# The spread of the experts' work over the scan's steps: z products weighed 6 instead of 4, output products 12 instead of 8

### What does this kernel compute?

```python
def mamba_mixer(x, ...):                       # B 2, L 2048, d_model 256, d_inner 512, d_state 16
    xp, z = split(x @ in_proj_w.T)
    xc = silu(causal_conv4(xp) + conv_b)
    dt, Bm, Cm = projections of xc             # dt = softplus(...)
    def step(h, ts):                           # the scan, 2048 steps
        h = h * exp(dt_t[..., None] * A) + (dt_t * u_t)[..., None] * B_t[:, None, :]
        return h, einsum('bds,bs->bd', h, C_t)
    y = scan(step) + xc * D
    return (y * silu(z)) @ out_proj_w.T
...
xn = layernorm(x)
s = xn + mamba_mixer(rmsnorm(xn)); s = s + silu(rmsnorm(s) @ mlp_w1.T) @ mlp_w2.T
g = silu(mixture_of_experts(xn))               # 8 experts, top 2, hidden 1024
return x + s * g
```

### What does the change do?

The weight of one z product in the spread goes from 4 to 6 and that of one output product from 8 to 12. Nothing else is edited, and no instruction is added or dropped; the experts' pieces move between steps, and with them the order on each engine and the banks.

```diff
-COST = {"UP": 4, "MT": 1, "DN": 9, "TR": 1, "IN": 4, "XD": 8, "DT": 2, "Z": 4, "OU": 8, "T1": 1,
+COST = {"UP": 4, "MT": 1, "DN": 9, "TR": 1, "IN": 4, "XD": 8, "DT": 2, "Z": 6, "OU": 12, "T1": 1,
         "M1": 4, "M2": 8}
```

### What does the profiler show before the change?

The page is one execution under the profiler, slowest core; times in us unless marked ns, Lnnn a source line. Parts: engine busy times, 40 slices in busy tenths (PEclk is TensorE's granted clock), DMA queues, the critical chain, the costliest instruction groups (busy, mean ns, idle before and its releaser), DMA issues.

```text
span 1473.6 us, 17729 instructions
## 1 busy us (share of the span) xinstructions
PE 1266.0 (86%) x4990; PEld 919.5 (62%) x4990; DVE 1251.9 (85%) x1559; ACT 894.3 (61%) x1972; POOL 1174.7 (80%) x626
## 2 busy tenths in 40 slices
PE   3876677989988988989998997999989998989987
PEld 2552222777766857866776766775867676746556
DVE  6589989899979997989889997999889988977853
ACT  4543435676857666676767675776757574645531
POOL 0444868788999889987999889988999799987840
PEclk8567887999999998999999999999999999979989
DMA  5764455787597758975798768886888579466641
GB/s 176 248 225 139 147 180 174 259 247 221 172 341 246 221 153 254 295 257 181 211 308 246 231 183 283 257 274 186 262 275 269 173 208 307 146 201 214 207 129 54
DMA packets 151554, 322.68 MB, mean 219 GB/s; under 512 B 21384, under 2 KB 36112, under 8 KB 146080
## 3 DMA queue, kind: packets, MB, share of 16 engines
q1 hardware_dynamic: 132256, 269.77, 54.8%
q0 software_dynamic: 13056, 41.95, 12.3%
q10 hardware_dynamic: 6144, 9.83, 1.9%
HBM read 256.61 MB, written 39.71 MB: 201 GB/s over the span
## 4 chain that ended last, share of the span: by engine, by line
POOL 33%; issue 28%; PE 15%; DVE 6%; ACT 3%; DMA 0%; POOLq 0%; DVEq 0%; ACTq 0%
POOL hxc L793 16%; POOL dbu L782 11%; PE prod L1074 10%; DVE state L1481 4%; POOL hxc L801 2%; PE prod L1126 2%; PE prod L1269 1%; PE prod L1270 1%; POOL dt L814 1%; POOL dtu L821 1%; POOL slot_x L767 1%; ACT late L1040 1%; DVE hxc L1437 1%; ACT state L869 1%; POOL hxc L808 1%
## 5 line engine op out<-in xcount | busy, mean ns | idle before, releaser
L1481 DVE TENSOR_TENSOR_SCAN state<-state,carry,dbu 128x512 f32<-128x512 f32 x512 | 657.7, 1284 | 92.5 <-ACT state L869 57.3
L782 POOL TENSOR_TENSOR dbu<-dtu,bb 128x1024 f32<-128x1024 f32 x244 | 599.7, 2464 | 50.9 <-DVE state L1481 50.5
L793 POOL TENSOR_TENSOR hxc<-hxc 128x1024 f32<-128x1024 f32 x155 | 374.9, 2419 | 96.9 <-DVE hxc L1437 96.8
L869 ACT ACTIVATE state<-dt,par 128x512 f32<-128x512 f32 x512 | 352.7, 692 | 55.7 <-DVE hxc L1437 40.6
L1437 DVE TENSOR_TENSOR hxc<-state,cb 128x512 f32<-128x512 f32 x512 | 353.8, 691 | 36.8 <-DVE state L1481 1.0
L1074 PE MATMUL prod<-late 128*128 128x256 f32 x1136 | 273.7, 399 | 50.3 <-DMA late<-moe 29.2
L1074 PEld LDWEIGHTS prod<-late 128*128 128x128 f32 x1136 | 230.6, 206 | 89.6 <-issue 60.2
L1074 PE MATMUL prod<-xsT,late 128*128 128x256 f32 (+1 forms) x1280 | 264.8, 362 | 14.5 <-DVE xc L1504 6.6
L1074 PEld LDWEIGHTS prod<-xsT,late 128*128 128x128 f32 x1280 | 224.8, 194 | 56.1 <-issue 20.3
L1126 PE MATMUL prod<-hxc,ident 128*128 128x512 f32 x212 | 120.8, 703 | 34.0 <-DVE hxc L1437 27.8
L867 ACT COPY carry<-state 128x1 f32<-128x1 f32 x384 | 60.8, 158 | 141.9 <-DVE hxc L1437 134.0
(11 more groups left out here) (171 smaller groups left out, 1321.9 us busy)
## 6 DMA issues: line engine op xcount, KB each, us to landing
cb<-bc_rows SPq DMA_DIRECT2D x256, 256.0 KB, 4.5
bb<-bc_rows SPq DMA_DIRECT2D x244, 256.0 KB, 5.3
late<-moe SPq DMA_DIRECT2D x80, 512.0 KB, 5.6
late<-moe SPq DMA_DIRECT2D x40, 1024.0 KB, 6.6
hxc<-hxc POOLq DMA_DIRECT2D x36, 512.0 KB, 7.5
slot_x<-xc SPq DMA_DIRECT2D x18, 512.0 KB, 5.3
xs<-slot_x SPq DMA_DIRECT2D x31, 256.0 KB, 5.8
slot_y<-ys ACTq DMA_DIRECT2D x31, 256.0 KB, 5.4
```

Of the source, the lines that this page charges most:

```text
L782: nc.gpsimd.tensor_tensor(dbu[:, v % 3, :, :], dtu[:, n % 2, 2 * h:2 * h + 2, :], b, ALU.mult).then_inc(dbu_ready, 1)
L793: nc.gpsimd.tensor_tensor(hxc[:, to, :, :], hxc[:, to, :, :], hxc[:, piece, :, :], ALU.add).then_inc(summed, 1)
L869: nc.scalar.activation(state[:, k % STATES, :], dt[:, (2 * n + h) % 3, k % 2, :], ACT.Exp, scale=par[:, P_ALOG + col(k):P_ALOG + col(k) + ...
L1481: nc.vector.tensor_tensor_scan(state[:, k % STATES, :], state[:, k % STATES, :], dbu[:, v % 3, c, :], carry[:, n % 2, col(k):col(k) + 1], ...
```

### What were the times without the change?

| | before |
|---|---|
| median of 3 runs | 1466.16 us |
| profiled execution, its time and its span | 1475.34 us, 1473.6 us |
| busy PE, DVE, POOL, ACT | 86%, 85%, 80%, 61% |
| granted TensorE clock, mean | 0.913 |

### Did it help?

Run time went up by 0.83%.

The changed kernel takes 1480.51 us (median of 12 runs, 1476.63 to 1483.19) against 1467.93 us (12 runs, 1463.89 to 1474.83): ratio 1.0083, 95% interval 1.0066 to 1.0100. It is slower, by 12.6 us between the medians. The profiled executions, 1482.80 us after and 1475.34 us before, differ by 7.5 us only; the rest of the difference is not in the two traces, and the part on what stays open comes back to it.

What follows compares the result with a forecast made beforehand. No engine alone was taken to bound the kernel, but the coupling of engines working in order. A gain of 5 us less 2.5 us gives 2.5 us, so 1466 goes to about 1464 us, 8 times in 10 between 1453 and 1476.

Steps and rivals of the forecast that it cites:

- What bounds the kernel: Six middle blocks: no engine alone; in-order coupling loses time, VectorE standing 43.7 us at its scan behind late decays.
- Where the pieces go: Each first quarter loses 8 units of experts' work, of 52; the third keeps its share, second and fourth gain 4 each.
- Relief of the first quarters: First quarters, TensorE packed: a third of the 16.2 us of VectorE's waiting for late decays should go, 5 us.
- Loss in the other quarters: More experts' work there: fourth quarters take back 1.5 us of 19.3, second quarters give back 1 us.
- The way to the slower side: Weight loads and banks fall worse in fourth quarters: 6 us more in two blocks, 1476 us; slower by over 0.5%: 0.27.

### Why was the prediction wrong?

**The outcome.** 1464 us was forecast, within 1453 to 1476, most likely no clear change; 1480.5 us was measured, 0.83% slower. The main cause is that the change takes experts' work out of the few steps behind a block's output products, in which the block is normed and its normed rows are transposed: 47 of 99 units of weight (as the spread counts it) in steps 16 to 19, over seven blocks, and 38 of 130 up to the first transpose. In that time ScalarE makes the norm (squares, a table load, the root, a table load back, scaling: about 7 us in block 1, from 300.5 to 307.5 us), and TensorE lives on experts' products that are ready. Moving only the 28 pieces, of 294, that the change takes out of steps 10 to 20 to later ones (with two that follow them) gave a ratio of 1.0063 (1.0045 to 1.0082); moving the 52 other pieces that the change makes later gave 0.9996 (0.9978 to 1.0013). In the changed kernel TensorE's gaps in steps 10 to 28 grew by 10 to 12 us, from 33.3 and 35.8 (two profiles of before) to 45.8 us. That the loss hangs on these 28 pieces is shown; that it is the missing ready work by which they cost is read from the traces and from the order of the ratios.

**What bounds the kernel: right that no engine bounds it alone, but the wait that was taken for the loss is no measure of it.** The prediction named engines that work in order, and put the loss in VectorE's wait for decays, which come late behind ScalarE's waits for TensorE. All busy times stayed within 2 us and that wait grew by 15.1 us. But with the 52 other later moves it grew too, from 47.5 to 55.0 us, and the kernel was no slower; with the 28 pieces it is 55.5 us at 1.0063.

**Where the pieces go: wrong, and the first step that failed.** The prediction took a quarter of a block (16 steps) as a bin: 8 units of 52 less in each first quarter, so 40 in blocks 2 to 6. The orders show 13, of 295 (59 a quarter). Its estimate also moved TensorE time into all three other quarters, though it had said that the third keeps its share. And the quarters whose times and waits it used begin about 3 steps later than those whose weights it summed, so steps 16 to 18, where the norm begins, lay in its first quarters by time and in its second ones by weight. The second output product (OUT1) and an input product stand at step 15, the last of the quarter, so their weight overshoots the even line there, and the experts' work pays for it in the steps that follow, which belong to the second quarter and are the ones in which the norm is made.

**Relief of the first quarters: wrong in sign.** A third of the late decays there, 5 us, was to go. In the first 16 steps of blocks 1 to 6 VectorE's wait for decays went from 21.7 to 32.0 us, and those steps got 9.8 us longer. That experts' work is only a load on TensorE was assumed and is the step that turned the sign. Experts' work is also what TensorE does while a chain through other engines runs: a unit costs about 0.45 us of TensorE (36.74 us for 82 units), and as an estimate each unit taken out between the second output product and the first transpose cost 0.3 to 0.5 us of the kernel (12.6 us for 38 in the changed kernel, 11.8 us for 25 with the 28 pieces, 5.2 us for 18 with ten of them in two blocks).

**Loss in the other quarters: small, and not the cause.** 1.5 us was put down for fourth quarters and 1 us for second ones. The fourth grew by 2.0 us, the second got 1.1 us shorter. The way to the slower side was named as one more wait for weights, 6 us in two of the six blocks' fourth quarters, 12 us in all and 1476 us. That 12 us is near the 12.6 us measured is luck: the longest wait for weights fell from 6.2 to 4.9 us, and the sum of these waits, 35.4 us, lies within the two profiles of before (32.6 and 35.6 us). A kernel with only the earlier moves, which fill those quarters, took 1469.8 against 1465.6 us, ratio 1.0031, and part of that is again work gone from the norm's stretch.

**How the missing work costs.** Two simple accounts have not held. With the transposes two steps later TensorE's wait for the normed rows, 22.1 us, vanished, and the changed kernel still took 1.0066 (1.0040 to 1.0092) of before, though 144 units then stood ahead of the first transpose: TensorE stood for relus and others in its place, 45.4 us in steps 10 to 28. With TensorE's 28 pieces late but ScalarE's relus and copies of transposes in their old places the ratio was 1.0084; with only ScalarE late it was 1.0133. Two engines that each work in order hand pieces back and forth around the norm, and it is enough that one comes late. These two kernels also set the engines' orders apart, so they do not give the shares of the 1.0063.

**What stays open.** Where in a block the lost time shows was not explained. With the 28 pieces it is in second quarters (43.8 instead of 41.6 us in block 1), in the changed kernel in first quarters. By whole blocks it is plainer: in the changed kernel blocks 1, 4 and 6, which lost 9, 9 and 13 units between the second output product and the first transpose, are 3.2, 2.1 and 5.7 us longer, and the other three between 1.9 us shorter and 0.7 us longer. A longer quarter alone is a poor pointer, since with the 52 other moves one first quarter took 48.5 instead of 43.6 us and the kernel was no slower.

Of the 12.6 us between the medians, the traces show 7.5, at nearly the same mean granted clock of TensorE (0.913 before, 0.914 after). The rest goes together with a lower granted clock. The 12 timed executions of the changed kernel have 0.915 in the mean; 57 of the kernel before, beside the experiments, have 0.922, and among these 57 a clock lower by 0.001 goes with about 0.9 us more. That makes an estimate of 6 us for the clock and 6 to 7 us for the rest. At a like clock the changed kernel is still slower: the 12 executions of the kernel before at 0.915 to 0.918 took 1466.5 to 1475.1 us, those of the changed kernel at 0.912 to 0.920 took 1476.6 to 1483.2 us. Whether TensorE's longer standing lowers the clock, or both come from something else, no run shows.

### What carries over to other kernels?

Background work that fills gaps is better placed by what it covers than by even load: find the chain through other engines (here a norm on ScalarE), and count how much work with ready inputs stands beside it, from its start on and not only ahead of the instruction that needs its end. A weight changed for one kind of work shifts all that follows it in the list, so look at the new order, step by step, before the sums. When a wait is removed and the time stays, sum the standing of that engine over the whole stretch: it may have changed its name only. And a wait that grows is not yet a loss: here one grew by 7.5 us and the kernel stayed as fast.

### What did the runs show that was not expected?

- The mean granted clock of the timed executions went with the time. In 17 executions of the kernel before, beside the runs with the later and the earlier moves, it lay between 0.916 and 0.930, and the time from 1472.64 us at 0.916 to 1458.59 us at 0.930. The changed kernel had 0.915 in the mean of 12, these 17 had 0.923. The clock does not rank the kernels by itself: with ScalarE alone late it was 0.916 at 1486 us, with all the later moves 0.915 at 1477 us.
- In the kernel before, block 4 already has a wait of 5.72 us in the same place, for the relus of an expert's UP product behind the norm work. The change replaced it by 6.24 us at the transposes.
- The profiled executions of the kernel before, 1475.34 and 1474.38 us, lie at the upper end of its timed ones: above all 17 just named (highest 1472.76 us), though others reached 1474.83 and 1475.14 us. The profiled execution of the changed kernel, 1482.80 us, is one of its 12 and the second slowest. A difference between two profiles can miss several microseconds of the difference between medians.
